# Stacked score rows, 17-row strips of head pairs and paired row maxima in a fused attention and feed-forward kernel

## What was changed

- A stack has 128 rows for a head: for each of the 16 channels, eight rows that pair high and low parts of the three features. One pass with all 128 rows replaces the 97-row pass. The high·high product of q·k and the shift row go into `strips`: 17 rows for a head, two heads side by side at rows 0 and 32, which replace the 48-row pass.
- `M` uses 16 rows of the strips of two heads, writes two PSUM banks, adds the causal mask by a matmul, and VectorE takes the maxima of two heads with a plain reduction. Fills go from 10 of 512 columns to 5 of 1,024 a quarter, for `M` and for `S`. Before the first `S` they use `ps_m`, after it `ps_w`.
- The causal mask of `S` covers two pieces of one bank with one matmul where they are two.
- The test for large weights: TensorE multiplies each 128-column block of the weights by itself (Gram), VectorE reduces the result and compares with the square of the limit.
- The branch comes later, and the body without the third product comes first.
- The down projection and the output projection accumulate in one PSUM sum; one addition to the input closes it.
- ORDER and the engine of many element-wise steps (TAKES) are new; a new step `BR` marks the branch, `HL` the low half of the hidden features, and `PB` the absolute value.

```diff
 ORDER = """
-    LN WU:0 W:0 W:1 T LT QK:0 AB:0 W:2 EL:0 CV:0 TH:0 WU:5 AA:0 QK:1 W:3 SQ:0 W:4 WU:2 AB:1 M:0.0.0 M:0.0.1 M:0.0.2
-    TH:1 CV:1 EL:1 MS:0 W:5 M:0.0.3 AA:1 M:0.0.4 RR:0 M:0.0.5 GG:0 CV:2 V M:0.0.6 SQ:1 TL:0 M:0.0.7 LW:0 WU:3 MS:1
-    M:0.0.8 WU:4 M:0.0.9 WU:1 RR:1 TRIG LW:1 TL:1 PP:0 LW:2 M:0.1.0 SC:0.1 CS:0.1 M:0.1.1 PP:1 LK GG:1 HI:0.1 M:0.1.2
-    SC:0.2 FG:0 LO:0.1 CS:0.2 FG:1 M:0.1.3 HH:0 SC:1.2 NS:0.0 HH:1 M:0.1.4 FG:2 HI:0.2 FG:3 LO:0.2 HH:2 M:0.1.5
-    M:0.1.6 HH:3 ST:0.0 FG:4 M:0.1.7 SC:1.1 M:0.1.8 FG:5 EXPS M:0.1.9 CS:1.2 S:0.0.0 M:1.0.0 NS:0.1 S:0.0.1 M:1.0.1
-    S:0.0.2 M:1.0.2 S:0.0.3 ST:0.1 M:1.0.3 S:0.0.4 PV:0.0 M:1.0.4 CS:1.1 S:0.0.5 M:1.0.5 S:0.0.6 M:1.0.6 S:0.0.7
-    M:1.0.7 S:0.0.8 M:1.0.8 HH:4 S:0.0.9 M:1.0.9 S:0.1.0 M:1.1.0 HI:1.2 PV:0.1 HH:5 M:1.1.1 HI:1.1 M:1.1.2 S:0.1.1
-    NS:1.0 LO:1.1 S:0.1.2 PV:0.2 OC:0 S:0.1.3 M:1.1.3 S:0.1.4 M:1.1.4 LO:1.2 OT:0 S:0.1.5 PV:1.0 S:0.1.6 M:1.1.5
-    ST:1.0 S:0.1.7 M:1.1.6 M:1.1.7 S:0.1.8 S:0.1.9 PV:1.1 PV:1.2 M:1.1.8 DN:0 M:1.1.9 S:1.0.0 OC:1 NS:1.1 DN:1 S:1.0.1
-    S:1.0.2 S:1.0.3 ST:1.1 S:1.0.4 S:1.0.5 Y:0 S:1.0.6 S:1.0.7 OT:1 S:1.0.8 DN:2 PV:2.0 S:1.0.9 S:1.1.0 PV:2.1 PV:2.2
-    DN:3 S:1.1.1 S:1.1.2 OC:2 AT:0.0 Y:1 S:1.1.3 S:1.1.4 S:1.1.5 S:1.1.6 S:1.1.7 S:1.1.8 PV:3.0 S:1.1.9 AT:0.1 OT:2
-    PV:3.1 PV:3.2 OP:0.0 OC:3.0 OT:3.0 OC:3.1 OP:0.1 OT:3.1 AT:1.0 AT:1.1 OP:1.0 OP:1.1"""
+    TH:0 LN WU:0 W:1 W:0 WU:1 T EL:0 QK:0 AB:0 CV:0 W:2 AA:0 AB:1 SQ:0 W:4 QK:1 TL:0 CV:1 MS:0 W:3 TH:1 EL:1 RR:0 TRIG
+    TL:1 AA:1 PP:0 WU:2 LW:0 CV:2 CS:0.2 PB:0 M:0.0.0 LW:1 LT GG:0 SC:0.1 LW:2 V SQ:1 LK HI:0.2 M:0.0.1 CS:0.1 M:0.0.2
+    BR SC:0.2 HI:0.1 LO:0.2 M:0.0.4 HL:0 FG:0 HH:0 M:0.0.3 LO:0.1 FG:1 NS:0.0 HH:1 HL:1 FG:2 M:0.1.2 HH:2 HL:2 M:0.1.0
+    PP:1 ST:0.0 FG:3 HH:3 HL:3 W:5 PB:1 FG:4 M:0.1.3 SC:1.1 M:0.1.4 SC:1.2 FG:5 HH:4 HH:5 EXPS RR:1 MS:1 M:0.1.1 HL:4
+    S:0.0.0 NS:0.1 S:0.0.1 GG:1 ST:0.1 M:1.0.2 HL:5 HI:1.1 S:0.0.2 S:0.0.3 M:1.0.0 PV:0.0 CS:1.1 S:0.0.4 HI:1.2 CS:1.2
+    M:1.0.1 LO:1.1 PV:0.1 S:0.1.0 M:1.0.3 S:0.1.1 PV:0.2 OC:0 S:0.1.2 M:1.1.2 S:0.1.3 OT:0 M:1.0.4 PV:1.0 PV:1.1 NS:1.0
+    LO:1.2 M:1.1.0 S:0.1.4 ST:1.0 M:1.1.4 OC:1 PV:1.2 M:1.1.1 M:1.1.3 S:1.0.0 DN:0 NS:1.1 S:1.0.1 OT:1 S:1.0.2 ST:1.1
+    S:1.0.3 S:1.0.4 PV:2.0 PV:2.1 OC:2 PV:2.2 S:1.1.0 DN:1 S:1.1.1 AT:0 DN:2 S:1.1.2 DN:3 S:1.1.3 OT:2 S:1.1.4 PV:3.0
+    PV:3.1 OC:3 PV:3.2 OP:0.0 OT:3 OP:0.1 AT:1.0 AT:1.1 OP:1.0 Y:0 Y:1 OP:1.1"""
 
 
 TAKES = {
-    "W:0": "V", "W:1": "G", "W:2": "G", "W:3": "G", "W:4": "G", "W:5": "G",
-    "CV:0": "G", "CV:1": "G", "CV:2": "A",
-    "AB:0": "V", "AB:1": "V", "PP:0": "A", "PP:1": "A",
-    "TL:0": "G", "TL:1": "G",
-    "CS:0.1": "G", "CS:0.2": "V", "CS:1.1": "G", "CS:1.2": "G",
-    "HI:0.1": "V", "HI:0.2": "G", "HI:1.1": "A", "HI:1.2": "G",
-    "LO:0.1": "G", "LO:0.2": "G", "LO:1.1": "G", "LO:1.2": "G",
-    "HH:0": "G", "HH:1": "V", "HH:2": "G", "HH:3": "G", "HH:4": "G", "HH:5": "V",
+    "W:0": "V", "W:1": "V", "W:2": "V", "W:3": "G", "W:4": "V", "W:5": "V",
+    "CV:0": "G", "CV:1": "G", "CV:2": "G", "SQ:0": "V", "SQ:1": "G", "PB:0": "V",
+    "PB:1": "A", "TH:0": "G", "TH:1": "V", "TL:0": "G", "TL:1": "G", "CS:0.1": "V",
+    "CS:0.2": "G", "CS:1.1": "G", "CS:1.2": "G", "HI:0.1": "G", "HI:0.2": "G", "HI:1.1": "V",
+    "HI:1.2": "V", "LO:0.1": "G", "LO:0.2": "V", "LO:1.1": "V", "LO:1.2": "G", "HH:0": "V",
+    "HH:1": "V", "HH:2": "V", "HH:3": "V", "HH:4": "V", "HH:5": "V", "HL:0": "G",
+    "HL:1": "V", "HL:2": "V", "HL:3": "G", "HL:4": "G", "HL:5": "V", "QK:0": "V",
+    "QK:1": "A", "V:": "V", "ST:0.0": "A", "ST:0.1": "A", "ST:1.0": "A", "ST:1.1": "V",
+    "OC:0": "V", "OC:1": "A", "OC:2": "A", "OC:3": "A",
 }
 
 
+M_FILL = [[(0, 0, 3, 0, 512), (1, 1, 3, 0, 512)],
+          [(0, 2, 3, 0, 512), (1, 3, 3, 0, 512)],
+          [(0, 0, 2, 0, 384), (1, 1, 2, 0, 384), (0, 0, 0, 384, 128), (1, 1, 0, 384, 128)],
+          [(0, 2, 2, 0, 384), (1, 3, 2, 0, 384), (0, 2, 0, 384, 128), (1, 3, 0, 384, 128)],
+          [(0, 0, 1, 0, 256), (1, 1, 1, 0, 256), (0, 2, 1, 256, 256), (1, 3, 1, 256, 256)]]
+
+
+S_FILL = [[(0, 0, 0, 0, 512), (1, 1, 0, 0, 512)],
+          [(0, 2, 0, 0, 512), (1, 3, 0, 0, 512)],
+          [(0, 0, 1, 0, 384), (1, 1, 1, 0, 384), (0, 0, 3, 384, 128), (1, 1, 3, 384, 128)],
+          [(0, 2, 1, 0, 384), (1, 3, 1, 0, 384), (0, 2, 3, 384, 128), (1, 3, 3, 384, 128)],
+          [(0, 0, 2, 0, 256), (1, 1, 2, 0, 256), (0, 2, 2, 256, 256), (1, 3, 2, 256, 256)]]
+FILLS = 5
+
+
+PV_PARTS = [((0,), 2), ((1, 3), 4), ((2,), 5)]
...
-        ps_s = ps("ps_s", [P, 2, 512])
-        ps_m = ps("ps_m", [P, 2, 512])
-        ps_o = ps("ps_o", [P, 512])
-        ps_t = ps("ps_t", [P, 512])
+        ps_m = ps("ps_m", [P, 4, 512])
+        ps_ot = ps("ps_ot", [P, 2, 512])
         ps_w = ps("ps_w", [P, 2, 512])
-
-
-
-        KH, Q, KL = range(3)
-        stacks = sb("stacks", [P, U, HU, 3, S], F16)
-        probs = sb("probs", [P, 2, QH * TRI])
-        t_hi = sb("t_hi", [P, U, 2, S], F16)
-        cs_hi = sb("cs_hi", [P, NF - 1, 2, S], F16)
-        part_lo = sb("part_lo", [P, NF, 2, S], F16)
+        ps_o, ps_t = ps_ot[:, 0], ps_ot[:, 1]
+
+
+
+        stacks = sb("stacks", [P, U, HU, 2, S], F16)
+        strips = sb("strips", [2 * ROW, U, HU // 2, 2, S], F16)
+        probs = sb("probs", [P, 2, FILLS, 2, 512])
+        dot_part = sb("dot_part", [P, U, 4, S], F16)
+        cs_part = sb("cs_part", [P, NF - 1, 4, S], F16)
...
+        first_s = min(n for n, s in enumerate(order) if s[0] == "S")
+        in_m = [s for s in order if s[0] in ("S", "LW") or (s[0] == "M" and order.index(s) < first_s)]
+
+        def m_banks(s):
+            return ps_m[:, 2 * (in_m.index(s) % 2):2 * (in_m.index(s) % 2) + 2] if s in in_m else ps_w[:]
...
             for s in order:
-
-                if s[0] in ("TH", "HI"):
-                    j, m = s[1], 0 if s[0] == "TH" else s[2]
-                    r = HD * m
-                    sp.wait_ge(hi_ready[j][m], 2)
-                    sp.dma_start(stacks[r:r + HD, j, :, KH:Q + 1, :].rearrange("p h a t -> p h (a t)"),
-                                 hi_part(j, m).rearrange("p a t -> p (a t)")).then_inc(hi_stacked[j][m], 16)
-                    sp.dma_start(stacks[R + r:R + r + HD, j, :, KH, :], hi_part(j, m)[:, 0]).then_inc(stacked[j][m], 16)
+                if s[0] == "TH":
+                    j = s[1]
+                    sp.wait_ge(hi_ready[j][0], 1)
+                    for odd in range(2):
+                        v = dot_part[:, j]
+                        pitch = v.ap[0][0]
+                        sp.dma_start(strips[ROW * odd:ROW * odd + HD, j].rearrange("p i a t -> p i (a t)"),
+                                     bass.AP(v.tensor, v.offset + odd * pitch, [[2 * pitch, P // 2], [QHI * S, 2], [1, S]])).then_inc(strip_stacked[j], 16)
+                elif s[0] == "HI":
+                    _, j, m = s
+                    sp.wait_ge(hi_ready[j][m], 1)
+                    sp.dma_start(stacks[3 * m - 1::8, j].rearrange("p h a t -> p h (a t)"), ends(part(j, m))).then_inc(stacked[j][m], 16)
                 elif s[0] in ("TL", "LO"):
                     j, m = s[1], 0 if s[0] == "TL" else s[2]
-                    r = HD * m
                     sp.wait_ge(lo_ready[j][m], 1)
-                    sp.dma_start(stacks[R + r:R + r + HD, j, :, Q, :], part_lo[:, m, 1]).then_inc(stacked[j][m], 16)
-                    sp.dma_start(stacks[r:r + HD, j, :, KL, :], part_lo[:, m, 0]).then_inc(stacked[j][m], 16)
+                    for z in range(2):
+                        sp.dma_start(stacks[3 * m + z::8, j].rearrange("p h a t -> p h (a t)"),
+                                     part(j, m)[:, 2 * z:2 * z + 2].rearrange("p a t -> p (a t)")).then_inc(stacked[j][m], 16)
                 elif s[0] == "ST":
                     _, j, q = s
-                    sp.wait_ge(shift_ready, 2 * j + q + 1)
-                    sp.dma_start(stacks[2 * R:2 * R + 1, j, QH * q:QH * q + QH, Q, :],
-                                 shift[:, q, :]).then_inc(shift_stored[j][q], 16)
-                elif s[0] == "OP" and s[1] == 1:
-                    z = s[2]
-                    sp.wait_ge(res_ready, z + 3)
+                    sp.wait_ge(shift_ready, nth(s) + 1)
+                    sp.dma_start(strips[HD::ROW, j, 2 * q:2 * q + 2, QRY, :], shift[:, q, :]).then_inc(shift_stored[j][q], 16)
...
                 elif k == "LW":
 
                     n = s[1]
-                    dve.wait_ge(ffn_hi[n], 1)
-                    dve.tensor_reduce(low[:, n:n + 1], hi_f[n], AX_X, ALU.max, apply_absolute_value=True).then_inc(folded, 1)
+                    dve.wait_ge(gram_ready, n + 1)
+                    dve.tensor_reduce(low[:, n:n + 1], m_banks(s).rearrange("p b c -> p (b c)")[:, 0:HID], AX_X, ALU.max).then_inc(folded, 1)
...
                     _, j, q, f = s
                     n = m_at[s]
                     dve.wait_ge(max_filled, n + 1)
-                    if n == 0:
```

(178 more changed lines are left out.)

432 lines of the change are left out of this document (221 added, 211 removed).

## The computation

```python
q = split(x @ Wq); k = split(x @ Wk); v = split(x @ Wv)
scores_dot = einsum('bihd,bjhd->bhij', q, k) * scale
q_amp = _amp_norm(q); k_amp = _amp_norm(k)
q_phi = math.pi * tanh(split(x @ Wqp)); k_phi = math.pi * tanh(split(x @ Wkp))
# q_cos = q_amp * cos(q_phi), q_sin = q_amp * sin(q_phi), the same for k
scores_phase = (einsum('bihd,bjhd->bhij', q_cos, k_cos) + einsum('bihd,bjhd->bhij', q_sin, k_sin)) * scale
scores = scores_dot + lam * scores_phase
attn = softmax(where(causal, scores, -inf))
out = einsum('bhij,bjhd->bihd', attn, v).reshape(b, s, d) @ Wo
# feed-forward, integer weights scaled by 1/127
h = silu(x @ wg.T) * (x @ wu.T)
x_out = x + out + h @ wd.T
```

## The kernel as it stood

| | before |
|---|---|
| median of 3 executions | 164.29 us (163.38 to 164.61) |
| span of the profiled execution, slowest core | 163.0 us |
| spans of the 8 cores | 153.4 to 163.0 us |
| TensorE busy | 143.2 us, 88% |
| VectorE busy | 73.5 us, 45% |
| ScalarE busy | 66.4 us, 41% |
| GpSimd busy | 43.7 us, 27% |
| VectorE row maxima (custom, 64) | 28.7 us |
| mean granted TensorE clock of that core | 0.738 |

### One profiled run, no edit

The page is one execution under the profiler, slowest core; times in us unless marked ns, Lnnn a source line. Parts: engine busy times, 40 slices in busy tenths (PEclk is TensorE's granted clock), DMA queues, the critical chain, the costliest instruction groups (busy, mean ns, idle before and its releaser), DMA issues.

```text
span 163.0 us, 2001 instructions; the slowest of 8 cores (153.4 to 163.0 us)
## 1 busy us (share of the span) xinstructions
PE 143.2 (88%) x681; PEld 57.2 (35%) x681; DVE 73.5 (45%) x207; ACT 66.4 (41%) x103; POOL 43.7 (27%) x41
## 2 busy tenths in 40 slices
PE   6869529899943999799999999999999999999971
PEld 4524203454411344222233213233554445333450
DVE  2771957769984499643322432233123100200272
ACT  3344981824990366622124534112135302742220
POOL 7150899531055099900003380000000000000000
PEclk9977955579998799955555555555799569965699
DMA  4699450822003919100000599000000000000003
GB/s 120 191 305 351 152 75 0 136 30 64 0 4 72 92 22 133 15 0 1 0 0 2 91 123 109 2 0 1 0 4 1 0 0 0 4 0 0 0 0 129
DMA packets 6059, 9.10 MB, mean 56 GB/s; under 512 B 768, under 2 KB 4128, under 8 KB 6048
## 3 DMA queue, kind: packets, MB, share of 16 engines
q1 hardware_dynamic: 6048, 8.95, 27.3%
HBM read 4.46 MB, written 0.52 MB: 31 GB/s over the span
## 4 chain that ended last, share of the span: by engine, by line
PE 74%; DVE 9%; DMA 7%; issue 5%; ACT 1%; SPq 0%; DVEq 0%
PE ps_s L888 10%; PE ps_o L902 10%; PE ps_m L858 9%; PE ps_s L887 8%; PE ps_w L763 8%; PE ps_s L889 6%; PE ps_w L751 4%; PE ps_w L800 3%; PE ps_w L821 3%; DMA stacks<-t_hi 3%; PE ps_m L888 3%; DMA x_in<-in_x 2%; DMA stacks<-shift 2%; DVE unread L631 2%; PE ps_w L755 2%
## 5 line engine op out<-in xcount | busy, mean ns | idle before, releaser
L631 DVE CUSTOM_DVE_ANT_0 unread<-ps_m,mask_m 128x512 bf16<-128x512 f32 (+3 forms) x64 | 28.7, 486 | 38.7 <-PE ps_m L858 38.7
L507 ACT ACTIVATE probs<-ps_s 128x512 f32<-128x512 f32 x30 | 17.9, 598 | 47.3 <-PE ps_s L889 47.2
L858 PE MATMUL ps_m<-stacks 16*128 16x512 f16 (+3 forms) x64 | 18.9, 389 | 10.4 <-issue 4.9
L887 PE MATMUL ps_s<-stacks 97*128 97x512 f16 (+3 forms) x48 | 19.9, 415 | 1.1 <-DMA stacks<-shift 1.1
L888 PE MATMUL ps_s<-stacks 48*128 48x512 f16 (+3 forms) x48 | 19.4, 403 | 0.0
L902 PE MATMUL ps_o<-probs,v_sb 128*17 128x512 f32 (+3 forms) x128 | 16.6, 654 | 0.0
L889 PE MATMUL ps_s<-mask_t,big_ident 128*128 128x128 f16 x48 | 13.2, 274 | 0.0
L858 PEld LDWEIGHTS ps_m<-stacks 16*128 16x128 f16 x64 | 4.7, 102 | 22.6 <-issue 15.8
L667 DVE TENSOR_TENSOR feat_w<-ps_w,feat_w 128x256 f16<-128x256 f32 x4 | 1.7, 423 | 21.5 <-ACT feat_w L522 21.5
L299 POOL TENSOR_TENSOR h_lo<-feat_w,h_hi 128x512 f16<-128x512 f32 x4 | 4.6, 1157 | 24.0 <-ACT h_hi L495 24.0
L751 PE MATMUL ps_w<-x_hi,w_f 128*128 128x512 f16 x32 | 9.3, 416 | 1.4 <-DVE x_lo L578 1.4
(11 more groups left out here) (129 smaller groups left out, 222.6 us busy)
## 6 DMA issues: line engine op xcount, KB each, us to landing
stacks<-part_lo SPq DMA_DIRECT2D x12, 128.0 KB, 4.7
stacks<-cs_hi SPq DMA_DIRECT2D x4, 256.0 KB, 4.4
probs<-in_w_gate SPq DMA_DIRECT2D x1, 768.0 KB, 9.8
probs<-in_w_up SPq DMA_DIRECT2D x1, 768.0 KB, 10.8
probs<-in_w_down SPq DMA_DIRECT2D x1, 768.0 KB, 12.0
x_in<-in_x SPq DMA_DIRECT2D x2, 256.0 KB, 3.6
stacks<-t_hi SPq DMA_DIRECT2D x2, 256.0 KB, 4.4
stacks<-cs_hi SPq DMA_DIRECT2D x4, 128.0 KB, 5.4
```

The source lines that it names most:

```text
L507: act.activation(probs[:, q, f * 512:(f + 1) * 512], s_bank(s), ACT.Exp, scale=SCORE).then_inc(exp_done, 1)
L631: ins = dve.tensor_tensor_reduce(unread[:, n % 2, col:col + width], ps_m[:, n % 2, col:col + width], mask_m[:, S - width:S], 1.0, LEAST, A ...
L858: ins = pe.matmul(ps_m[:, n % 2, col:col + width], stacks[0:HD, j, head, Q, qt * P:(qt + 1) * P], stacks[0:HD, j, head, KH, 0:width], star ...
L887: pe.matmul(o, stacks[0:2 * R + 1, w, head, KH, keys], stacks[0:2 * R + 1, w, head, Q, queries], start=True, stop=False)
```

## Expected

TensorE was taken to bound the kernel from 67.48 to 151.74 us. From 164.3 us: scores -10.5, maxima +1, before the scores -1, end -1, giving 152.8, rounded to 152 us; range 143 to 160 in 8 of 10 cases.

## Timing with the edit

The kernel now needs 17.6% less time.

The kernel after takes 135.01 us (median of 4 executions, 134.46 to 136.65) against 163.83 us before: a ratio of 0.824, 95% interval 0.816 to 0.832. Run again beside other kernels it took 136.26 us, a ratio of 0.818 (0.787 to 0.848). The forecast was 152 us with 143 to 160 as its range, so the way was right and the size was missed: 29 us came off and not 12.

What follows compares the result with a forecast made beforehand.

Steps and rivals of the forecast that it cites:

- TensorE bounds the scores, and what comes off there comes off the end: From 67.48 to 151.74 us TensorE is busy without a gap, so what it saves there comes off the end.
- Each pass costs its columns plus about 0.11 us: Score passes at 1.2 GHz: 0.54 us for 512 columns, 0.22 us for a 128-column mask; 15.4 us a quarter.
- the first pass stays at 6.0 us a quarter: The first score pass was to cost 6.0 us a quarter after the change, as before.
- The clock stays: Scores: about 6.5 us saved in the two slow quarters, about 4 us in the other two at the higher clock.
- Strips of two heads overlap: Second score pass: strips of two heads in separate row groups cost 3.0 to 3.8 us a quarter instead of 6.0.
- The rival with no overlap: Scores and maxima: row groups do not overlap, time near 170 us; no own chance, slower by over 1% got 0.06.
- Fewer masks in the scores: Score masks go from 16 matmuls to 10 a quarter, 3.5 to 2.8 us.
- 1 us back for the maxima's masks: Row maxima gain 10 mask matmuls a quarter, 5.4 to about 5.8 us, so about 1 us back.
- About 1 us gained before the scores: Before 67.48 us: weight test and branch gain, GpSimd's first high half may delay a transfer by 1 us; 1 us gained.
- One sum at the end saves 1 us: At the end, output and feed-forward product share one sum, saving steps of 0.68 and 0.69 us: about 1 us.
- The new order: Order of steps over the whole kernel: the forecast gave it no term.
- The sum: Whole kernel: 164.3 - 10.5 + 1 - 1 - 1 = 152.8, rounded to 152 us.

## Review

### Why the prediction was too slow

The main cause of the measured 29 us is that passes with few rows of contraction (48 and 16) no longer stand between passes with many (97 and 128). I call 16 and 17 rows, 48 rows, and 97 and 128 rows three row classes. Each change from one class to another leaves a hole of about 0.107 us on TensorE, at either clock (0.10 to 0.14 us by kind of change), and a stretch full of holes is also granted a lower clock. With the 48-row pass of the scores alone made 97 rows tall, the old kernel went from 164.84 to 143.73 us; with the maxima's passes tall as well it took 130.56 us. The second cause is the overlap of two heads' strips: the new kernel took 11.4 us more with all strips read from the same rows.

- *TensorE bounds the scores, and what comes off there comes off the end.* Right. The first full score pass starts at 65.70 us against 67.48 us, and 28 us of the gain lie behind it. It holds less strictly after: behind 67.18 us TensorE idled for 9.7 of 65.8 us, 5.7 us of it in waits for row maxima whose banks are single, most of the rest at the tail.
- *Each pass costs its columns plus about 0.11 us, so the first pass stays at 6.0 us a quarter (one group of four heads).* This step failed. The 0.11 us was read from rows in which each pass had another row class than its neighbours, and was put on every pass. It belongs to the change of class: four 128-row passes of 1,024 columns together take 0.44 us, which is 2.2 us a quarter at 2.4 GHz and would be 4.3 us at 1.2 GHz, and 97 rows behind 97 rows start 0.22 us apart at 2.4 GHz. The trace of the kernel before already held passes without a hole: 128-row feed-forward passes of 256 columns start 0.21 us apart at 1.2 GHz, each with its own weight load. From the first full score pass on the changes went from 164 to 52, 112 x 0.107 = 12 us at any clock. For the scores alone the forecast counted 34 to 42 such holes a quarter (16 stack passes, 8 to 16 strips, 10 masks), where the trace has 13 a quarter with the maxima among them. (A change in the width of the weights, 128 columns to 17 or 4, leaves a hole of this size too; with these counted the numbers are 182 and 62.)
- *The clock stays: 0.51 for two quarters and 0.75 for the others.* Never said, but used in the sum, and a miss too. It was 0.73 and 0.91. The new kernel without its strips' overlap was run in two orders: 128-row and 17-row passes grouped, and taking turns. Same instructions, same data, and the time rose by 20.6 us, of which about 10 us are holes (96 more changes) and the rest is clock. The table shows the clocks of the cores in each kernel, over all executions:

| kernel | changes of row class from the first full score pass on | cores with a mean clock under 0.86 | median of the cores | lowest |
|---|---|---|---|---|
| before (on two chips) | 164 | 112 of 112 | 0.76 and 0.75 | 0.665 |
| after, strips without overlap, passes taking turns | 148 | 43 of 48 | 0.80 | 0.751 |
| before, second score pass 97 rows tall | 36 | 29 of 48 | 0.84 | 0.777 |
| before, that and the maxima's passes 128 rows tall | 0 | 20 of 48 | 0.92 | 0.802 |
| after, strips without overlap | 52 | 7 of 32 | 0.87 | 0.848 |
| after, in the order of before | 48 | 11 of 32, 8 in one execution | 0.90 | 0.734 |
| after | 52 | 0 and 3 of 32 (two runs) | 0.89 and 0.90 | 0.793 |

That more holes bring the clock down is shown by the two kernels that differ in nothing but the order of passes (43 of 48 and 7 of 32). That holes are not all of it is shown by the kernel with no change of row class, in which 20 of 48 cores still fell. What else sets a core's clock is open; the same program and execution had both kinds. So the share of the clock in the 29 us can't be given exactly.
- *Strips of two heads overlap, as the four heads of a probability product do.* Right, though the row that it leaned on shows another kind of overlap: the passes of a probability product have all 128 rows and weights of 17 columns, the strips have 17 rows and weights of 128 columns. The rival with no overlap, 170 us, was wrong in size: without it the kernel took 146.42 us. Of the 10.5 us that the sum took off the scores about 8 us were the strips', and it gave about 1 us back for the maxima with their new masks. The overlap in both together measured 11.4 us.
- *Fewer masks in the scores, 1 us back for the maxima's masks.* The masks share the class of the 128-row passes and run hole-free beside them (two of 256 columns and the hole behind them take 0.31 us at 2.4 GHz). Their term is small either way.
- *About 1 us gained before the scores: the weight test and the branch, less up to 1 us for the first high half on GpSimd.* The size was about right (1.8 us), the parts were not. The 4.42 us of issue at the branch is gone; in its place TensorE waits 1.5 us for a row maximum. The first feed-forward pass starts at 44.57 us and not at 51.87, but more of the other passes stand behind it, and of these 7.3 us 1.8 are left at the first score pass. The high half on GpSimd delayed nothing: its first transfer is issued at 16.0 us, before at 18.67. TensorE's two longest waits after are shown below. The first is for the squares, now on VectorE, but the group sums behind it start at 25.64 us, close to the 25.2 us before; the second, for row maxima, lies in the scores:

```profile
PE ps_w L799 <- DVE amp_work L599: 9.5, 1, 9.5
PE ps_w L872 <- DVE row_max L619: 4.2, 3, 2.3
```

- *One sum at the end saves 1 us.* Not seen. From the start of the last 24 or 32 passes of `PV` to the end it is 11.3 us before (151.74 to 163.0) and 11.0 us after (122.04 to 133.0).
- *The new order.* No term, and rightly: in the old order the new kernel took 137.18 us.
- *The sum.* Its 152.8 us are nearer to 153 than to the 152 us given.

The Trainium skill, "TensorE: Matmul & The Clock Gate", Part 1, holds that "the default state is throttled, and activity releases the throttle". The traces agree where TensorE idles: in the kernel after the clock is 0.50 from 20 to 26 us, with TensorE busy for 0.36 us of them. They don't where it works: in the old kernel with its 48-row pass made 97 rows tall, one core ran 44 us at 0.53 with a busy share of 100% on the page, and another ran them at 1.00. There the measurement decides, and the busy share can't tell which of the two a core gets.

### What to carry to other kernels

Read the cost of a matmul as the step between starts, in a place where its neighbours are alike and in one where they are not; if the difference depends on the neighbour, it is a change of rows and not the pass that costs. Put passes of like row count together, or make a short pass tall: at 2.4 GHz a 512-column pass of 97 rows took 0.22 us ahead of another pass of 97 rows, and one of 48 rows between 97 and 128 rows 0.32 us. When a change closes holes on TensorE, forecast with both clocks, since the same program (the old kernel with its 48-row pass made 97 rows tall) took 121 us on one core and 140 us on another.

### What the runs showed that I had not expected

- A change of row class costs about 0.11 us at 1.2 GHz (0.54 us for 512 columns, which alone are 0.43) and at 2.4 GHz (0.32 us, alone 0.21) alike.
- A change in the width of the weights costs about as much: in the old kernel with all score and maxima passes tall, 128 columns before a pass with 17-column weights took 0.15 us at 2.4 GHz, before one of the same width 0.05 us.
- One program, one execution, one load of all cores (the old kernel with its 48-row pass made 97 rows tall): five cores at a clock of 0.92 to 0.94 with 121 to 126 us, three at 0.79 to 0.81 with 137 to 140 us. The slowest of eight counts, so a kernel whose cores fall now and then is timed by those that fall.
- Two 17-row matmuls of 512 columns at rows 0 and 32 take the time of one (0.32 us with the hole behind them, 0.53 us if both are at row 0).
